# One head at a time with two query tiles a step: mixing over 256 columns, byte masks, and k and v loaded once a head

### What does this kernel compute?

```
q = (x @ Wq + bq).reshape(16, 1024, 8, 64)      # k and v alike
logits = einsum('bqhd,bkhd->bhqk', q, k) / 8
logits = where(adj > 0, logits, -1e9)
attn = softmax(logits, axis=-1)
out = einsum('bhqk,bkhd->bqhd', attn, v).reshape(16, 1024, 512)
out = relu(out @ Wo + bo)
result = layernorm(x + out)
```

### Which lines change?

A unit is now one head against all eight query tiles; a step takes query tiles s and s+4 of that head, where it took two heads of one query tile. The mix uses 256 moving columns (all eight query tiles), with even key blocks in one column half of the array and odd key blocks in the other, in two chunks over two of the four steps. The two halves are copied out of PSUM by ACT separately, and POOL adds the odd part to the even part for every two heads. ACT takes over the normalising of one of the two tiles of a step. q and k of a head are loaded into both row halves; v is loaded once per head into one of two buffers, and stored by the first stage in head order. The masks are bytes (1 where there is no edge), in two sets, and Wq and bq are scaled by -2^-80 so that a 1 outweighs any score. The output projections of a batch run during the next batch, and the loop body holds two batches.

```diff
-    HALVES = 2
-    T = 4
-    UNITS = HALVES * PAIRS
+    T = QT // 2
+    UNITS = HEADS
-    CHUNKS = ((0, 11), (11, 22), (22, FJ))
+    PAIRED = FJ // 2
+    CHUNKS = 2
+    CW = PAIRED // CHUNKS
-    TAIL = 26
+    TAIL = 44
...
-        return o // T * (STEPS // HALVES) + 23 + T * (o % T)
+        return o // QT * STEPS + 39 + T * (o % QT)
...
-                        sp.dma_start(v_all[one(b), :, :, KB * tile + a, :].rearrange("o g c d -> c (o g) d"),
+                        sp.dma_start(v_all[one(b), :, :, KB * tile + a, :].rearrange("o h c d -> c (o h) d"),
...
-        mask = sb("mask", [P, QT, N], BF16)
+        mask = sb("mask", [P, 2, QT, N], U8)
-        prob_t = sb("prob_t", [P, 2, 2, FJ, T, BLK], F32)
+        prob_t = sb("prob_t", [P, 2, FJ, 2, T, BLK], F32)
-        att_hi = sb("att_hi", [P, 2, PAIRS, P], F32R)
+        att_odd = sb("att_odd", [P, N], F32)
+        att_hi = sb("att_hi", [P, PAIRS, P], F32R)
...
+            def load_v(b, u, quarters):
+                until(sp, part_mixed, b, UNITS * CHUNKS, (u - 1) * CHUNKS)
                 sp.nop(nofuse=True)
+                for i in quarters:
+                    sp.dma_start(v_block[i * BLK:(i + 1) * BLK, u % 2, :, :],
+                                 v_all[one(b + u // UNITS), u % HEADS, :, :, :].rearrange("o c j d -> c (o j) d")
+                                 ).then_inc(v_in[u % 2], 16)
...
+            def normalise(b, t):                                  # POOL, tile 0 only
+                until(pool, inverted, b, STEPS, t + 1)
+                pool.nop(nofuse=True)
+                part = prob[:, t % RING, 0, :]
+                nc.gpsimd.tensor_scalar(part, part, row_inv[:, t % RING, 0:1], 1.0, ALU.mult, ALU.mult
+                                        ).then_inc(normed[0], 1)
+            def add_odd(b, par, g):
+                until(pool, halves_kept, b, 2 * UNITS, 4 * (g + 1))
+                part = att[:, par ^ (g // PAIRS & 1), g % PAIRS, :]
+                nc.gpsimd.tensor_tensor(part, part, att_odd[:, :], ALU.add).then_inc(att_kept, 1)
...
-                for j in range(*CHUNKS[c]):
+                for j in range(c * CW, (c + 1) * CW):
                     for i in range(KB):
                         rows = slice(i * BLK, (i + 1) * BLK)
-                        for head in range(2):
-                            cols = slice(head * HD, (head + 1) * HD)
-                            last = nc.tensor.matmul(mixed[cols, i, 0:T * BLK], v_block[rows, j, cols],
-                                                    prob_t[rows, u % 2, head, j, :, :].rearrange("p t r -> p (t r)"),
-                                                    start=j == 0, stop=j == FJ - 1)
+                        for odd in range(2):
+                            cols = slice(odd * HD, (odd + 1) * HD)
+                            last = nc.tensor.matmul(mixed[cols, i, 0:QT * BLK], v_block[rows, u % 2, 2 * j + odd, :],
+                                                    prob_t[rows, u % 2, 2 * j + odd, :, :, :]
+                                                    .rearrange("p e t r -> p (e t r)"),
+                                                    start=j == 0, stop=j == PAIRED - 1)
...
+            def normalise(b, t):                                  # ACT, tile 1
+                until(act, inverted, b, STEPS, t + 1)
+                part = prob[:, t % RING, 1, :]
+                nc.scalar.activation(part, part, ACT.Copy, scale=row_inv[:, t % RING, 1:2]).then_inc(normed[1], 1)
+            def keep_halves(b, par, u):
...
+                nc.scalar.activation(att_part(par ^ (u // UNITS & 1), u % HEADS), mixed_part(0), ACT.Copy
+                                     ).then_inc(halves_kept, 1)
+                nc.scalar.activation(odd_part(u % HEADS), mixed_part(1), ACT.Copy).then_inc(halves_kept, 1)
...
+            def slot(b, par, t):                                  # ACT
+                if there(b, t + 1, STEPS):
+                    exponential(b, t + 1, 0)
                 u = t // T - 1
+                if t % T == 2 and there(b, u, UNITS):
+                    keep_halves(b, par, u)
+                for o in outs_of(b, t, 1):
+                    clip(b, o)
+                if there(b, t + 1, STEPS):
+                    exponential(b, t + 1, 1)
+                for o in outs_of(b, t, -2):
+                    split_high(b, par, o)
+                if there(b, t + 1, STEPS):
+                    normalise(b, t + 1)
```

More of the change, by code:

```diff
@@ L232, in batch @@
                     act.wait_ge(bias_in, 48)
+                    nc.scalar.activation(bias_qk[:, 0, :], bias_qk[:, 0, :], ACT.Copy, scale=SHRINK
+                                         ).then_inc(bias_done, 1)
+                    act.wait_ge(bias_done, 1)
                 for n in range(ITEMS):
@@ L317, in attend, with outs_of, masks_of, there @@
     Z_RING = 2
-    TAIL = 26
+    TAIL = 44
     def out_slot(o):
-        return o // T * (STEPS // HALVES) + 23 + T * (o % T)
[L323 to L328, removed]
+        return o // QT * STEPS + 39 + T * (o % QT)
+    def outs_of(b, t, shift=0):
+        return [o for o in range(-2 * QT if b is not FIRST else 0, QT)
+                if out_slot(o) + shift == t and not (isinstance(b, int) and b * QT + o < 0)]
+    def masks_of(b, t, shift=0):
+        if b is LAST:
+            return []
+        begun = not (isinstance(b, int) and b == LAST - 1)
+        return [n for n in range(QT + begun) if T * n + shift == t]
     def rounds(engine, slot):
         for t in range(-AHEAD, STEPS):
[L332 to L335, removed]
-        for t in range(STEPS + TAIL):
[L337 to L345, removed]
+            slot(FIRST, 0, t)
+        for t in range(STEPS):
+            slot(FIRST + 1, 1, t)
+        with engine.Fori(1, BATCH // 2 - 1) as r:
+            for p in range(2):
+                for t in range(STEPS):
+                    slot(r * 2 + p, p, t)
+        for t in range(STEPS):
+            slot(LAST - 1, 0, t)
+        for t in range(STEPS + TAIL):
+            slot(LAST, 1, t)
+    def there(b, n, per):
+        return not (b is FIRST and n < 0) and not (b is LAST and n >= per)
     with ExitStack() as ctx:
@@ L392, in attend @@
         qk_in = [sem(f"qk_in{n}") for n in range(2)]
-        v_in = [sem(f"v_in{n}") for n in range(NC)]
-        adj_in_done = [sem(f"adj_in_done{n}") for n in range(2)]
+        v_in = [sem(f"v_in{n}") for n in range(2)]
+        first_in = sem("first_in")
+        first_made = sem("first_made")
+        adj_done = sem("adj_done")
         x_in = [sem(f"x_in{n}") for n in range(2)]
         edges_made = sem("edges_made")
-        first_made = sem("first_made")
         masks_made = sem("masks_made")
@@ L424, in _, with load_qk @@
         @block.sync
         def _(sp):
-            def load_qk(r, u):
-                b, half, g = r + u // UNITS, u % UNITS // PAIRS, u % PAIRS
-                until(sp, scored, r, STEPS, (u - 1) * T)
+            def load_qk(b, u, e):
+                h = u % HEADS
+                rows, of = slice(e * HD, (e + 1) * HD), slice(h % 2 * HD, (h % 2 + 1) * HD)
+                until(sp, scored, b, STEPS, (u - 1) * T)
                 sp.nop(nofuse=True)
-                sp.dma_start(q_part[:, u % 2, :, :].bitcast(F32),
-                             qk_all[one(b), g, :, QH:QL + 1, half * T * P:(half + 1) * T * P]
+                sp.dma_start(q_part[rows, u % 2, :, :].bitcast(F32),
+                             qk_all[one(b + u // UNITS), h // 2, of, QH:QL + 1, e * T * P:(e + 1) * T * P]
@@ L469, in _ @@
[L469 to L492, removed]
+                sp.dma_start(rows_of(out, b + o // QT, o % QT), z[:, o % Z_RING, :]).then_inc(z_free[o % Z_RING], 16)
@@ new lines, in _ @@
+            for e in range(2):
+                load_qk(FIRST, 0, e)
+            for t in range(T):
+                for n in (t, t + T):
+                    sp.dma_start(adj_first[:, n * N:(n + 1) * N], rows_of(adj, FIRST, n)).then_inc(first_in, 16)
+                if t == 0:
+                    sp.dma_start(wo_raw, wo.rearrange("(g p) n -> p g n", p=P)).then_inc(wo_in, 16)
+                    sp.dma_start(bias_raw, bo.rearrange("(a n) -> a n", a=1).to_broadcast([P, D])).then_inc(bias_in, 16)
+                sp.wait_ge(first_in, (t + 1) * 32)
@@ new lines, in _ @@
+            load_v(FIRST, 0, range(KB))
+            for e in range(2):
+                load_qk(FIRST, 1, e)
+            def slot(b, par, t):
+                u, e = (t + 6) // T, (t + 6) % T
+                if e < 2 and there(b, u, UNITS) and not (b is FIRST and u < 2):
+                    load_qk(b, u, e)
+                u, e = (t + 2) // T, (t + 2) % T
+                if e < 2 and there(b, u, UNITS) and not (b is FIRST and u < 1):
+                    load_v(b, u, (2 * e, 2 * e + 1))
+                for n in masks_of(b, t, -2):
+                    load_adj(b, n)
+                for o in outs_of(b, t, -1):
+                    load_x(b, o)
```

(162 more changed lines are left out.)

199 lines of the change are left out of this document (82 added, 117 removed).

### What did one profiled run look like?

How to read it: one execution, slowest core, us unless ns; L and a number is a source line. 1 busy time by engine, 2 the same in 40 slices (tenths; PEclk the granted TensorE clock), 3 DMA queues, 4 the chain that set the end, 5 groups by cost and what they waited for, 6 DMA issues and landing times.

```text
span 4497.8 us, 182750 instructions
## 1 busy us (share of the span) xinstructions
PE 3711.7 (83%) x77952; PEld 2880.0 (64%) x77952; DVE 2843.9 (63%) x3753; ACT 1680.0 (37%) x2727; POOL 2299.6 (51%) x2560
## 2 busy tenths in 40 slices
PE   8999999998677778877778777787878877777786
PEld 6888888886456656666656555665666665665565
DVE  3333333333777777777767777777777777777773
ACT  2122222221344444444434444444444444444442
POOL 0000000000566767767766766776676766676665
PEclk9999999999799999899988988988998888899998
DMA  6555555555676666766666667676677667676663
GB/s 213 172 194 198 171 196 196 168 196 170 170 193 178 184 188 184 198 186 176 191 181 178 179 190 185 175 191 185 178 196 188 178 189 190 172 199 182 173 189 87
DMA packets 346771, 821.57 MB, mean 183 GB/s; under 512 B 48768, under 2 KB 114304, under 8 KB 329600
## 3 DMA queue, kind: packets, MB, share of 16 engines
q1 hardware_dynamic: 345984, 810.22, 63.6%
HBM read 608.70 MB, written 201.33 MB: 180 GB/s over the span
## 4 chain that ended last, share of the span: by engine, by line
PE 56%; issue 17%; DVE 2%; DMA 0%; POOL 0%; SPq 0%; ACT 0%; DVEq 0%; POOLq 0%
PE mixed L601 25%; PE score L585 20%; PE mixed L615 10%; PE mixed L612 2%; DVE prob L706 1%; DVE prob_t L716 1%; DMA k_part<-qk_all 0%; DMA adj_in<-in_adj_dram 0%; POOL z L538 0%; DVE stats L723 0%; SPq L445 0%; POOL att_lo L530 0%; DVE neg_max L706 0%; ACT z L662 0%; DVEq L33 0%
## 5 line engine op out<-in xcount | busy, mean ns | idle before, releaser
L638 ACT ACTIVATE prob<-prob,neg_max 128x1024 f32<-128x1024 f32 x1024 | 1174.7, 1148 | 1508.6 <-DVE neg_max L706 1508.6
L706 DVE CUSTOM_DVE_ANT_0 prob<-score,mask 128x1024 f32<-128x1024 f32 x1024 | 1211.2, 1220 | 812.7 <-PE score L585 762.7
L601 PE MATMUL mixed<-prob_t,v_block 32*64 32x128 f32 x65536 | 1204.8, 283 | 411.1 <-issue 408.1
L601 PEld LDWEIGHTS mixed<-prob_t,v_block 32*64 32x64 f32 x65536 | 1035.1, 135 | 639.9 <-issue 636.1
L716 DVE STREAM_TRANSPOSE prob_t<-prob 128x1024 f32<-128x1024 f32 x1024 | 1211.8, 1222 | 13.4 <-POOL prob L525 13.2
L525 POOL TENSOR_SCALAR prob<-prob,row_inv 128x1024 f32<-128x1024 f32 x1024 | 1139.5, 1126 | 89.4 <-POOL row_inv L519 89.4
L585 PE MATMUL score<-k_part,q_part 64*128 64x512 f32 x6144 | 953.4, 440 | 259.7 <-issue 210.6
L585 PEld LDWEIGHTS score<-k_part,q_part 64*128 64x128 f32 x6144 | 585.3, 200 | 502.9 <-issue 330.2
L519 POOL TENSOR_TENSOR row_inv<-row_sum,neg_one 128x2 f32<-128x2 f32 x512 | 361.4, 706 | 889.5 <-ACT prob L638 880.4
L500 POOL MEMSET bias_pad<- 128x512 f32 x1 | 0.5, 524 | 1100.2 <-POOLq L52 1100.2
L221 ACT ACTIVATE out_qk<-bank,bias_qk 128x512 fp32r<-128x512 f32 x256 | 176.0, 689 | 809.4 <-PE bank L181 801.0
(11 more groups left out here) (43 smaller groups left out, 2805.2 us busy)
## 6 DMA issues: line engine op xcount, KB each, us to landing
v_block<-v_all SPq DMA_DIRECT2D x1024, 176.0 KB, 4.3
qk_all<-out_qk SPq DMA_DIRECT2D x256, 512.0 KB, 2.8
k_part<-qk_all SPq DMA_DIRECT2D x128, 1024.0 KB, 10.2
v_block<-v_all SPq DMA_DIRECT2D x512, 160.0 KB, 6.5
q_part<-qk_all SPq DMA_DIRECT2D x128, 512.0 KB, 5.8
adj_in<-in_adj_dram SPq DMA_DIRECT2D x128, 512.0 KB, 10.6
x_raw<-in_x_t_dram SPq DMA_DIRECT2D x32, 1024.0 KB, 7.8
v_all<-out_v SPq DMA_DIRECT2D x512, 64.0 KB, 1.6
```

What stands on the lines that cost most here:

```text
L601: last = nc.tensor.matmul(mixed[cols, i, 0:T * BLK], v_block[rows, j, cols], prob_t[rows, u % 2, head, j, :, :].rearrange("p t r -> p (t r)"),
L638: nc.scalar.activation(part, part, ACT.Exp, bias=neg_max[:, t % RING, head:head + 1], scale=-1.0, accum_out=row_sum[:, t % RING, head:head ...
L706: nc.vector.tensor_tensor_reduce(out=prob[:, t % RING, head, :], in0=score[head][:, :], in1=mask[:, q_tile(t), :], scale=-SCALE, scalar=3e ...
```

### What were the times without the change?

| what | value |
|---|---|
| time, median of 3 runs | 4456.93 us (4442.08 to 4480.02) |
| profiled execution's own time / its span | 4499.63 us / 4497.8 us |
| PE busy, PEld busy | 3711.7 us (83%), 2880.0 us, 77952 instructions each |
| DVE busy | 2843.9 us (63%): mask and extreme 1024 passes of 1220 ns, transpose 1024 passes of 1222 ns |
| POOL busy | 2299.6 us (51%): normalise 1024 passes of 1126 ns |
| ACT busy | 1680.0 us (37%) |
| start of the second stage | about 1100 us (POOL's first instruction ends an idle time of 1100.2 us) |
| chain that ended last | PE 56%, issue 17%, DVE 2% |
| DMA | 821.57 MB; queue q1 is 63.6% of the 16 engines' span |
| instruction queue q8 | 598 packets, 9.80 MB |
| loads of v, second stage | 1024 of 176 KB and 512 of 160 KB |

### What happened to the run time?

The kernel now needs 8.4% less time.

The kernel after takes 4092.53 us (median of 4 runs, 4089.03 to 4092.74) against 4468.48 us of the kernel before beside it: a ratio of 0.916, 95% interval 0.910 to 0.922. The profiled execution's span is 4090.7 us.

A forecast was written before the change was run, and what follows sets the result against it. The prediction took ACT, about 22 us a unit, as the bound, and 23.2 us with remaining stops and slow-clock steps. 128 x 23.2 = 2970, plus 1100 for the first stage and 30 for tail and stores: 4100 us, range 3850 to 4370.

The forecast's parts named there:

- the stops are instruction supply, and go with the records: Second stage, PE: stops of 408 us in all are PE out of fetched instructions; halving the mix's records removes most.
- a unit without stops: Second stage: a clean unit sits near DVE's limit, four passes of 1.22 us a step, 20 us with the moments.
- The mix's own cost: PE's mix: a wider record costs at most 29 to 32 ns, so a unit's mix falls from 8.1 to about 7.7 us.
- First stage and tail: Outside the second stage: 1100 us for the first stage, plus 30 for the longer tail and smaller v stores.
- ACT's 22 us a unit: Second stage, ACT: in-order steps of 4.7 to 4.9 us, plus copies 2.2 and clip 0.6, need about 22 us a unit.
- two steps of 5.4 us: Second stage, PE: two such steps, one idle beside DVE and one with the projection make 21 us a unit.
- slow-clock steps: Second stage, PE: some steps at the slow clock, allowed for with remaining stops in the 23.2 us a unit.
- an allowance for remaining stops: Second stage, PE: some stops stay; with some slow-clock steps they bring the unit to 23.2 us.
- The rival: Second stage: ACT's delayed chain holds up transposes, PE idles and runs slow; 27.5 us a unit, 4650 us; slower 0.11.

### Why was the prediction right in its time and wrong in one of its terms?

The kernel went from 4468 to 4093 us because the change halves the mix's matmul records, and PE had been stopping for want of instructions. With only the mix widened to 256 columns, and nothing else of the change, the kernel before took 3801 us, and PE's idle time with no releaser ("issue") fell from 693 to 19 us, ahead of the mix from 408 to 17. (That kernel leaves out the odd key blocks' weights, so it is good for its time only.) With the records doubled again in the kernel after, it took 4891 us, and 565 us of such stops ahead of the mix were back. In the kernel before, 99% of the stops ahead of the mix end 1.2 to 1.7 us after a 16.4 KB packet has landed on the instruction queue; 9% of moments taken at random do. The prediction was 4100 us.

- **That the stops are instruction supply, and go with the records: right.** It had read a stop of 3.14 us inside a chunk as PE without instructions and expected most of them to go. After, the mix's idle time is 2.5 us. It counted too few: it took the 408 us ahead of the mix for all of them, but another 285 us of the same kind stood ahead of the scores and the projections. Its sum did not suffer, as it priced a unit without stops from DVE's passes, at 20 us; with the wide mix alone a unit takes 20.6. It left open what the loads add: with half of v's bytes left out the kernel before took 4373 us, 111 us less, so they lengthen the stops but don't make them. The wide mix ran with 19 us of stops while the DMA engines were 88% busy.
- **The mix's own cost: right.** It allowed at most twice the 15.9 ns of a record, 29 to 32 ns; a record of 256 columns takes 29.0 ns (3.71 us for 128), 7.4 us a unit.
- **First stage and tail: right.** The first stage ends at 1099.6 us against 1100.2. From the end of the last mix to the end of the span it is 80 us against 47, 33 us more, where it allowed 30 for both.
- **That ACT's 22 us a unit set the pace: wrong.** This is the step that failed. It priced two exponentials with the read of their sums at 1.15 + 0.19 us each, one after the other. ACT was not the slowest: in 1000 us of the second stage it was busy 742 us and waited 173 us for POOL's inversion, 20.8 us a unit of 22.7. The trace after shows that the read overlaps the pass, and the next exponential starts 1.14 us after the one before it (timeline, ACT):

```profile
2501.18 1.14 ACT L680 ACTIVATE prob<-prob,neg_max 128x1024 f32<-128x1024 f32 x1
...
2502.22 0.19 ACT L680 ACTIVATION_READ_ACCUMULATOR prob<-prob,neg_max 128x1 f32 x1
2502.32 1.14 ACT L680 ACTIVATE prob<-prob,neg_max 128x1024 f32<-128x1024 f32 x1
```

  That is 0.2 us less per exponential, 1.6 us a unit. And with half of ACT's normalising left out, 1.7 us a unit, the kernel after took 4088 us against 4093: ACT is not what the end waits for.
- **What set the pace in its place: the order of PE's steps.** The prediction had the pieces (two steps of 5.4 us, one in which PE idles, slow-clock steps), but priced them at 21 us, below ACT. Measured, the two mix steps take 5.2 us each, longer than DVE's 4.7 us of passes; DVE then waits for scores. In the step without a mix PE waits 3.09 us for DVE, and its next scores take 2.93 us at a granted clock of 0.50. In 1000 us of the second stage a unit takes 22.7 us, where the wide mix in three even chunks takes 20.6. Putting that wide mix into two chunks raised the kernel from 3801 to 4018 us. No run gives the changed kernel three chunks, so for that kernel itself the cost of its two is argued, not measured.
- **The rest, 75 us between 4018 and 4093 us, is not taken apart by a run.** The longer tail is 33 us of it by the traces. The copy of the second half out of PSUM holds up POOL's and then DVE's work, 37 us of waiting in every 1000, but with seven eighths of that copy left out the wait was 2 us and the kernel still took 4083 us: the wait went over to PE's scores.

So the sum came out close: 23.2 us a unit and 30 us for the end make 23.4 a unit, and 23.4 was measured. That closeness is in part luck, with ACT's 22 us standing where the steps of PE and DVE belong, and an allowance for remaining stops that were gone. The rival, a slower kernel through ACT's chain and a slow PE, had the slow clock right and its price far too high: the halved records were worth about 680 us, and the two-chunk order and the rest gave back 291.

The Trainium skill, page "TensorE: Matmul & The Clock Gate", section "HAM oscillation — how this bites in real kernels", tells of a kernel whose PE waits for a DMA between bursts of matmuls, falls to the low clock, and starts each burst cold. The trace agrees on the fall, with a wait for DVE in the DMA's place: a granted clock of 1.00 in the mixes, 0.50 in the scores after the 3.09 us of waiting, and 0.88 in the mean of 1000 us of the stage. With the wide mix alone in three chunks PE waited 1.67 us there, the scores behind it ran at 1.00, and the mean was 0.97.

### What carries over to other kernels?

Where PE issues many small matmuls, count its instructions as well as its columns: if it stops inside a chunk with no releaser, and starts again at a steady distance after a packet of the instruction queue (here 1.2 to 1.7 us), widen the moving operand until the records halve, before anything else is rebuilt. Then spread what is left evenly over the steps: in the kernel before with the wide mix, the same matmuls in three chunks, not two, were worth 217 us, as no step was longer than DVE's work and PE kept its clock. A wait that an experiment removes can come back at the next engine, so judge a wait by the span, not by its own microseconds.

### What did the hardware show beyond that?

- At the end of the kernel before, PE got 256 instructions about every 3.75 us even with few loads in flight (128 matmuls in 2.10 us, then a stop of 1.65 us): a packet took 1.0 to 1.4 us, the matmuls went on 1.2 to 1.5 us after its end, and the next packet began 1.1 us after that. Meanwhile 32-row by 64-column matmuls of 128 columns, with their weight loads, use 256 instructions up in 2.1 us. With 256 columns they last 3.7 us, and the stops vanish.
- Bursts seem to matter, and not the mean alone: the same 512 records a unit took 26.5 us spread over three steps, and 29.6 us ((4889.0 - 1100) / 128) in two steps of the changed kernel. The two kernels differ in more than that, so this points to bursts and does not isolate them.
- Storing v in head order more than tripled the packets under 512 bytes (48768 to 167552), and a store's time to land went only from 1.6 to 1.7 us; the first stage didn't lengthen.
